# Queries and keys projected once and spread by 0/1 patterns, with six context tiles in the last attention unit

**Trace summary.** The page is one execution under the profiler, slowest core; times in us unless marked ns, Lnnn a source line. Parts: engine busy times, 40 slices in busy tenths (PEclk is TensorE's granted clock), DMA queues, the critical chain, the costliest instruction groups (busy, mean ns, idle before and its releaser), DMA issues.

```text
span 450.2 us, 7833 instructions
## 1 busy us (share of the span) xinstructions
PE 429.6 (95%) x2915; PEld 277.0 (62%) x2915; DVE 355.5 (79%) x625; ACT 313.7 (70%) x571; POOL 155.2 (34%) x168
## 2 busy tenths in 40 slices
PE   8899999999999999999999999999989999999992
PEld 6453444444434344435877887787866868988882
DVE  5998887888999999245799777789799748678756
ACT  3638988888989898889668878877966852332220
POOL 5736035522683554002433444343433520000000
PEclk9999999999999999999999999999999999999997
DMA  7300000000000000003300300000000000000000
GB/s 271 102 1 0 3 2 1 1 1 2 0 1 1 1 2 1 1 1 95 95 0 0 95 1 1 1 0 2 1 0 1 0 0 3 1 0 1 24 1 23
DMA packets 6862, 8.37 MB, mean 19 GB/s; under 512 B 1572, under 2 KB 5160, under 8 KB 6824
## 3 DMA queue, kind: packets, MB, share of 16 engines
q1 hardware_dynamic: 6264, 7.61, 5.3%
q10 hardware_dynamic: 560, 0.26, 0.2%
HBM read 7.35 MB, written 0.52 MB: 17 GB/s over the span
## 4 chain that ended last, share of the span: by engine, by line
PE 75%; DVE 15%; ACT 5%; issue 4%; POOL 1%; POOLq 0%; DVEq 0%; ACTq 0%
PE psum L848 15%; PE psum L834 13%; PE psum L1031 6%; DVE hid L1304 4%; PE psum L929 3%; PE psum L1016 3%; PE psum L1018 3%; PE psum L1017 3%; PE psum L930 3%; PE psum L942 3%; PE psum L931 3%; PE psum L943 3%; PE psum L944 3%; DVE neg_max L1110 3%; PE psum L749 2%
## 5 line engine op out<-in xcount | busy, mean ns | idle before, releaser
L1110 DVE TENSOR_REDUCE neg_max<-psum 128x2 f32<-128x1024 f32 x128 | 149.2, 1220 | 16.4 <-PE psum L803 15.5
L636 ACT ACTIVATE probs<-psum 128x512 f32<-128x512 f32 x256 | 135.1, 597 | 18.1 <-PE psum L834 15.5
L550 POOL TENSOR_TENSOR hid_lo<-hid,hid_hi 128x512 fp32r<-128x512 f32 (+1 forms) x51 | 66.4, 1302 | 117.5 <-ACT hid_hi L650 117.5
L1304 DVE TENSOR_TENSOR hid<-gelu,psum 128x512 f32<-128x512 f32 (+1 forms) x102 | 69.4, 685 | 29.4 <-ACT gelu L666 25.0
L848 PE MATMUL psum<-probs,v_strip 128*32 128x256 f32 x1024 | 81.6, 391 | 2.1 <-ACT o_T L628 1.4
L650 ACT CAST hid_hi<-hid 128x512 fp32r<-128x512 f32 (+1 forms) x102 | 62.8, 616 | 17.1 <-DVE hid L1304 16.2
L666 ACT ACTIVATE gelu<-psum 128x512 f32<-128x512 f32 (+1 forms) x102 | 61.1, 599 | 18.2 <-PE psum L931 17.6
L834 PE MATMUL psum<-q_st,k_st 32*128 32x512 f32 x256 | 72.9, 495 | 0.4 <-ACT full L581 0.4
L834 PEld LDWEIGHTS psum<-q_st,k_st 32*128 32x128 f32 x256 | 32.2, 181 | 51.6 <-ACT probs L636 25.1
L803 PE MATMUL psum<-k_st,q_st 32*128 32x512 f32 x232 | 57.2, 494 | 0.7 <-DVE q_st L1100 0.5
L687 ACT ACTIVATE silu<-psum 128x512 f32<-128x512 f32 x32 | 19.0, 598 | 48.0 <-PE psum L1018 48.0
(11 more groups left out here) (163 smaller groups left out, 651.4 us busy)
## 6 DMA issues: line engine op xcount, KB each, us to landing
ctx_rows<-in_ctx SPq DMA_DIRECT2D x5, 640.0 KB, 8.9
w_rows<-in_L_ffn_w_weight SPq DMA_DIRECT2D x1, 1024.0 KB, 5.8
x_rows<-in_x SPq DMA_DIRECT2D x2, 256.0 KB, 4.2
out<-x_rows SPq DMA_DIRECT2D x2, 256.0 KB, 2.3
wqkv<-in_L_attn_qkv_w ACTq DMA_DIRECT2D x1, 192.0 KB, 3.5
bias_v<-in_L_attn_qkv_b ACTq DMA_DIRECT2D x1, 64.0 KB, 7.1
wproj<-in_L_attn_proj_w SPq DMA_DIRECT2D x1, 64.0 KB, 9.5
bias_p<-in_L_attn_proj_b SPq DMA_DIRECT2D x1, 64.0 KB, 9.8
```

The source lines that it names most:

```text
L550: nc.gpsimd.tensor_tensor(hid_lo[0:rows, k % 4, :], hid[0:rows, k % 3, :], hid_hi[0:rows, k % 4, :].bitcast(f32), ALU.subtract).then_inc(x ...
L636: nc.scalar.activation(probs[:, n % 2, hh, :], bank, ACT.Exp, scale=SCALE).then_inc(score_done, 1)
L1110: V.tensor_reduce(neg_max[:, u, kh, b, 2 * p:2 * (p + 1)], slot.rearrange("p (h k) -> p h k", h=2), axis=AX.X, op=ALU.max, negate=True).th ...
L1304: V.tensor_tensor(hid[0:rows, k % 3, :], gelu[0:rows, k % 2, :], cross_bank(k)[0:rows, :], ALU.mult).then_inc(xa_hid, 1)
```

**Timings so far.**

| what | value |
|---|---|
| time, median of 3 runs | 452.65 us (452.16 to 453.39) |
| profiled execution, time / span | 451.91 / 450.2 us |
| TensorE, VectorE, ScalarE, GpSimd busy | 95%, 79%, 70%, 34% of the span |
| first product of a maximum | 12.13 us |
| first score product on the chain that ended last | 38.32 us |
| last two maxima's products | 178.67 us |
| first product of the cross stage | 204.77 us |
| one row maximum on VectorE (L1110), mean | 1220 ns x128 |
| one exponential on ScalarE (L636), mean | 597 ns x256 |

**Task.**

```python
qkv = x @ qkv_w + qkv_b
q, k, v = ...                       # 16 heads of 8
attn = softmax(einsum('bnhd,bmhd->bhnm', q, k) * scale)
out = einsum('bhnm,bmhd->bnhd', attn, v) @ proj_w + proj_b
x = layernorm(x + out)
x1 = einsum('eth,efh->etf', x, ctx); x2 = x1 (the same context)
x = layernorm(x + einsum('etf,efh->eth', gelu(x1) * x2, ctx))
x = layernorm(x + experts(x))       # top 2 of 8, silu(gate) * up
```

**Change tried.** Queries and keys are each projected by one fp32 product per half of x (four products in all, with 128 plain rows). Bias and split into high and low parts are done once on those: ScalarE writes the high part, VectorE (GpSimd for the last) the low part. A build is then two fp32r products that spread 32 rows of the high and of the low part into the stack by 0/1 patterns, each in its own row group of TensorE, and ScalarE copies the result into the stack; nothing is subtracted afterwards. The copies of the keys for single heads move from ScalarE to GpSimd. Seven context tiles stand ahead of the steps, none in steps 0 to 53, and six at steps 54 to 61, in slots of the maxima and copied by VectorE. GpSimd splits those six columns after the last maxima and their rows during the cross stage.

```diff
-PROLOGUE = {0: ("build", 3), 2: ("build", 4), 4: ("build", 5), 6: ("values", 0), 8: ("context", 0), 9: ("values", 1),
-            11: ("context", 1), 12: ("build", 6), 13: ("context", 2), 15: ("build", 7), 17: ("build", 8), 19: ("build", 9)}
-IN_STEPS = {0: ("build", 10), 1: ("context", 3), 3: ("context", 4), 4: ("context", 5), 5: ("context", 6), 9: ("build", 11),
-            11: ("context", 7), 12: ("context", 8), 13: ("build", 12), 14: ("context", 9), 17: ("context", 10),
-            19: ("build", 13), 20: ("context", 11), 21: ("context", 12), 25: ("build", 14), 29: ("build", 15)}
+PROLOGUE = {0: ("project", 3), 1: ("build", 2), 2: ("values", 0), 4: ("values", 1), 5: ("build", 3), 6: ("context", 0),
+            8: ("context", 1), 9: ("build", 4), 10: ("context", 2), 12: ("context", 3), 13: ("build", 5), 14: ("context", 4),
+            16: ("context", 5), 17: ("build", 6), 18: ("context", 6), 19: ("build", 7)}
+IN_STEPS = {3: ("build", 8), 5: ("build", 9), 9: ("build", 10), 12: ("build", 11), 17: ("build", 12), 20: ("build", 13),
+            25: ("build", 14), 28: ("build", 15)}
+TAIL_CONTEXTS = {54: 7, 55: 8, 57: 9, 59: 10, 60: 11, 61: 12}
...
+            def head_keys(kh):
+                pool.wait_ge(rows_marked, 2)
+                pool.wait_ge(score_done, build_tile(2 * kh) + 1)
+                for hh in (2, 3, 0, 1):
+                    nc.gpsimd.tensor_scalar(k_head[:, hh, halves[kh]], k_st[:, 0, halves[kh]].bitcast(f32), head_rows[:, hh:hh + 1], 1.0,
+                                            ALU.mult, ALU.mult).then_inc(k_head_set, 1)
...
+            split_max(7)
+            for c in range(FIRST_TAIL, CTX_CHUNKS):
+                split_columns(c)
             for k in range(XA):
...
+                if k % 4 == 1 and FIRST_TAIL + k // 4 < CTX_CHUNKS:
+                    split_rows(FIRST_TAIL + k // 4)
...
             def take_build(b):
-                nc.scalar.activation(full[:, b % FULLS, :], bank, ACT.Identity, bias=bias_col[:, g, w:w + 1]).then_inc(score_done, 1)
+                if w:
+                    nc.scalar.activation(k_st[:, g, halves[th]], bank, ACT.Identity, bias=top_rows[:, 0:1]).then_inc(score_done, 1)
+                else:
+                    nc.scalar.copy(q_st[:, g, halves[th]], bank).then_inc(score_done, 1)
...
             def build(b):
-                mm(tile(), w_rep[:, w, GH * g:GH * (g + 1), :, :].rearrange("p h r d -> p (h r d)"), x_T[:, halves[th]],
-                   start=True, stop=True).then_inc(score_ready, 1)
+                bank = tile()
+                rows = slice(ROWS * g, ROWS * (g + 1))
+                mm(bank, patterns[rows, 2 * w, :, :, :].rearrange("p h r d -> p (h r d)"), parts_hi[rows, i, :], start=True, stop=False)
+                mm(bank, patterns[rows, 2 * w + 1, :, :, :].rearrange("p h r d -> p (h r d)"), parts_lo[rows, i, :],
+                   start=False, stop=True).then_inc(score_ready, 1)
...
+                if n in TAIL_CONTEXTS:
+                    context_transposes(TAIL_CONTEXTS[n])
...
             def cross_sum(k):
-                if k == 0:
-                    pe.wait_ge(rows_low, CTX_CHUNKS)
+                if k < XJ and k % 4 == 0:
+                    pe.wait_ge(rows_low, k // 4 + 1)
...
+            for i in range(FIRST_PROJECTIONS):
+                w, _ = PROJECTIONS[i]
+                ve.wait_ge(score_done, i + 1)
+                V.scalar_tensor_tensor(out=parts_lo[:, i, :], in0=score_bank(i), scalar=bias_in[:, w:w + 1],
+                                       in1=parts_hi[:, i, :].bitcast(f32), op0=ALU.add, op1=ALU.subtract).then_inc(low_made, 1)
...
+            def take_tail_context(c):
+                _, col, width = context_chunk(c)
+                slot = vec_slot()
+                V.tensor_copy(ctx_T[:, col:col + width], slot[:, 0:width]).then_inc(vec_free, 1)
```

More of the change, by code:

```diff
@@ L55 @@
 WT_CHUNKS = NE + NE // 2
-FIRST_BUILDS = 3
+PROJECTIONS = ((1, 0), (0, 0), (1, 1), (0, 1))
+FIRST_PROJECTIONS = 3
+FIRST_BUILDS = 2
+FIRST_TILES = FIRST_PROJECTIONS + FIRST_BUILDS
 BUILDS = 4 * NG
-FULLS = 4
 SPLIT_AT = UT + 2
-WIDE_WARM_UP, FIRST_FILL = 4, 4
+WIDE_WARM_UP, FIRST_FILL = 4, (1, 2)
 PROJ = (56, 9)
@@ L122, in tiles_before_step, with tile_of, project_tile, last_build_for @@
     splits = 1 + sum(1 for m in range(n) if m % KB == KB - 1 and m // KB + 1 < UNITS)
-    return FIRST_BUILDS + early + later + splits + GH * n
+    return FIRST_TILES + early + later + splits + GH * n
 def turned_maxima_tile(u):
     if u == 0:
-        return FIRST_BUILDS + sum(1 for t in range(SPLIT_AT) if between_max_tiles(t))
+        return FIRST_TILES + sum(1 for t in range(SPLIT_AT) if between_max_tiles(t))
     return tiles_before_step(KB * u) - GH // 2 - 1
-def context_tile(c):
+def tile_of(what):
     for t in range(UT + LEAD):
-        if between_max_tiles(t) == ("context", c):
-            return FIRST_BUILDS + sum(1 for s in range(t) if between_max_tiles(s)) + (t >= SPLIT_AT)
+        if between_max_tiles(t) == what:
+            return FIRST_TILES + sum(1 for s in range(t) if between_max_tiles(s)) + (t >= SPLIT_AT)
     for n in range(STEPS):
-        if between_scores(n) == ("context", c):
+        if between_scores(n) == what:
             return tiles_before_step(n) + GH // 2
[L143 to L147, removed]
+def project_tile(i):
+    return i if i < FIRST_PROJECTIONS else tile_of(("project", i))
 def build_tile(b):
[L152 to L159, removed]
+    return FIRST_PROJECTIONS + b if b < FIRST_BUILDS else tile_of(("build", b))
+def last_build_for(t):
+    u, i = divmod(t, UT)
+    if u >= NG:
+        return 2 * NG + u
+    return 3 * u + (2 if i >= UT // 2 else 1)
+def tail_job(c):
+    n = [m for m, chunk in TAIL_CONTEXTS.items() if chunk == c][0]
+    attended = sum(1 for u in range(1, UNITS) if KB * u + 2 <= n)
+    first_half = sum(1 for m in (PROJ[0], PROJ[0] + 1, PROJ[0] + 6) if m <= n)
+    return MAX_TILES + attended + first_half + c - FIRST_TAIL
 FOUR_FROM = tiles_before_step(MAX_STEPS)
@@ L228, in build @@
         builds_only = ExitStack()
-        full = sb("full", [P, FULLS, HALF], f32, builds_only)
-        high_v = sb("high_v", [P, HALF], f32r, builds_only)
-        high_p = sb("high_p", [P, HALF], f32r, builds_only)
+        parts_hi = sb("parts_hi", [P, 4, HALF], f32r, builds_only)
+        parts_lo = sb("parts_lo", [P, 4, HALF], f32r, builds_only)
+        full = sb("full", [P, HALF], f32, builds_only)
         wqkv = sb("wqkv", [P, 3 * C], f32, builds_only)
-        w_rep = sb("w_rep", [P, 2, H, 4, D], f32, builds_only)
         x_T = sb("x_T", [P, N], f32, builds_only)
-        bias_col = sb("bias_col", [P, NG, 2], f32, builds_only)
-        low_rows_of = sb("low_rows_of", [P, 2], f32, builds_only)
+        fold = sb("fold", [P, GH, D], f32, builds_only)
         top_rows = sb("top_rows", [P, 1], f32, builds_only)
@@ L343, in build @@
         pre_bias = sem("pre_bias")
-        w_spread = sem("w_spread")
+        x_turned = sem("x_turned")
+        warm_set = sem("warm_set")
+        patterns_clear = sem("patterns_clear")
         rows_marked = sem("rows_marked")
-        x_turned = sem("x_turned")
+        patterns_set = sem("patterns_set")
+        low_made = sem("low_made")
+        late_high = sem("late_high")
+        late_low = sem("late_low")
         x_T_half = [sem(f"x_T_half{n}") for n in range(2)]
-        built_v = sem("built_v")
-        built_p = sem("built_p")
         vec_ready = sem("vec_ready")
@@ L435, in _ @@
             pool.wait_ge(ident_made, 1)
-            nc.gpsimd.memset(ident_rep[:, :, 0, :], 0.0).then_inc(ident_spread, 1)
-            nc.gpsimd.tensor_copy(ident_rep[:, :, 1:4, :], ident[:, :].rearrange("p (h d) -> p h d", d=D).unsqueeze(2)
-                                  .broadcast_to([P, H, 3, D])).then_inc(ident_spread, 1)
+            nc.gpsimd.tensor_copy(full[:, 0:2 * P].rearrange("p (n c) -> p n c", c=P),
+                                  ident[:, :].unsqueeze(1).broadcast_to([P, 2, P])).then_inc(warm_set, 1)
+            nc.gpsimd.memset(patterns[:, :, :, :, :].bitcast(f32), 0.0).then_inc(patterns_clear, 1)
             nc.gpsimd.memset(m_pad[:, :, :].bitcast(f32), 0.0).then_inc(constants_set, 1)
@@ L446, in _, with part_last @@
                                         pattern=[[1, n], [-1, n]], channel_multiplier=0).then_inc(masks_made, 1)
[L448 to L458, removed]
+            def head_keys(kh):
[4 more added lines that the diff above has]
+                                            ALU.mult, ALU.mult).then_inc(k_head_set, 1)
+            def part_last():
+                pool.wait_ge(score_done, project_tile(3) + 1)
+                nc.gpsimd.tensor_copy(parts_hi[:, 3, :], full[:, :]).then_inc(late_high, 1)
+                pool.wait_ge(late_high, 1)
+                nc.gpsimd.tensor_tensor(parts_lo[:, 3, :], full[:, :], parts_hi[:, 3, :].bitcast(f32), ALU.subtract).then_inc(late_low, 1)
             def bias_values(n):
```

(124 more changed lines are left out.)

36 lines of the change are left out of this document (4 added, 32 removed).

**Outcome.** The edit cost 0.94% of the run time.

The changed kernel takes 456.95 us (median of 6, 453.86 to 460.41) where the kernel before took 452.50 on the same chip (451.88 to 453.39): a ratio of 1.0094, 95% interval 1.0052 to 1.0135. The profiled execution took 460.41 us with a span of 458.7, against 451.91 and 450.2.

The account below looks back on a forecast made before the run. TensorE was taken to set the pace in attention steps with an extra tile, every engine but GpSimd running close to full. -8.4 + 1.0 - 0.8 + 2.1 = -6.1 us gave 446.5 us, range 442.5 to 450.0.

Parts of the forecast that it names:

- the price of the new builds: In the attention steps: each pair of single-pass 32-row products takes 0.55 us on TensorE, 4.4 us for eight.
- The work that leaves the steps: Steps up to 53: ten context tiles (6.5 us) and six fp32 builds (6.3) go, eight builds come; TensorE loses 8.4 us.
- given back for VectorE: Attention steps: 1.0 us of the saving does not show, as VectorE's two maxima make a bare step about as long.
- The context tiles: In the attention steps: one context tile adds 0.65 us to a bare step of 2.24 us.
- The fp32 build: In the attention steps: one build of two fp32 passes adds 1.05 us to a bare step.
- Ahead of the steps: Before the attention steps: last fp32 builds no longer stand between maxima and first scores, perhaps 0.8 us won.
- the first maximum was to stay near 12 us: Ahead of the steps: VectorE's first maximum still comes near 12 us.
- The six context tiles in the last unit: Last attention unit, paced by ScalarE: each step with a tile takes 0.35 us more, 2.1 us for six.
- GpSimd's six row splits in the cross stage: Cross stage, strongest way to slower: 1.9 us splits between low parts, each holding sums up 1.3 us, give about 454.3 us.

**Why the prediction was wrong.**

The forecast was 446.5 us, 6.1 below the kernel before; the kernel took 456.95, 4.4 above it. The step that failed is the price of the new builds: the forecast counted them by their length alone, 0.55 us each, and put their effect on TensorE's clock at nothing, without a reason. That clock is the main cause. In the profiled execution it was granted at half, 1.2 GHz, from 34.5 to 62 us, through the end of the work ahead of the steps and most of the first attention unit; a step took 3.48 us there instead of 2.24. With the new builds on 128 rows of TensorE instead of 32, and nothing else of them changed, the half clock shrank from 27.5 us to 3.4 in that region, and the stretch from the first maximum to the end of the first unit took 47.98 us instead of 55.02. So the clock cost at least 7.0 us of that execution, 460.41 us. That is a floor, as the run with wide builds was at half clock for those 3.4 us itself. Two estimates are higher. The 23.7 us from the first score product at 38.27 us to the end of the half clock, at 3.48 us a step instead of 2.24, lose 8.5 us. And the times of the six executions go with their mean clock, from 453.86 us at 0.982 to 460.41 at 0.966; a straight line through them gives about 450 us at the 0.994 of the kernel before, 10.6 less than the profiled execution and 7 less than the median. So with the clock up the changed kernel would take some 450 to 452 us, by estimate: up to 2.5 us less than the kernel before, where 6.1 were forecast.

Which part of the change did it is shown too: with the projections and builds alone, context tiles in their old places, the clock fell at 34 us, the mean clock of all four executions was 0.974 to 0.978, and the kernel took 457.66 us; with the context tiles moved alone the clock stayed up through the attention, the mean was 0.991 to 0.996 in ten executions, and the kernel took 453.74. The Trainium skill says in "TensorE: Matmul & The Clock Gate", "What's actually happening", that the clock is seen in two states, half and full, that half is the default, and that activity of the engine releases it. The traces agree: finer windows show 0.50 or 1.00, and values between where one holds a change.

Step by step:

- The work that leaves the steps was to be worth 8.4 us, of which 1.0 was given back for VectorE. Too much. From the end of the first unit to that of the sixth, at full clock, the change saved 4.2 us, where the same terms give 5.9 for that part (six context tiles at 0.65 and five fp32 builds at 1.05, less six new ones at 0.55), or 4.9 if all that was given back lies there. The context tiles were right, 0.63 each. The fp32 build was mis-sized: a unit with two of them and nothing else took 21.54 us, one without 19.90, so 0.82 each. I had read 1.05 from one step, and later steps make part of that up. The new build was right: 0.54 by the same count, 0.55 forecast.
- Ahead of the steps 0.8 us were to be won, and the first maximum was to stay near 12 us. It came at 13.72 instead of 12.13. Most of that is not the change: in this execution the transposes of x began at 6.02 us instead of 5.31 and took 1.72 us instead of 1.15. With the builds of the kernel before and only the context tiles moved, they began at 6.02 too, and the first maximum came at 13.38; with the new builds and idle products in the steps they began at 5.26, and it came at 12.49. At a like start the longer chain of projection, split, build and copy thus costs 0.3 to 0.4 us, and the slow start some 1.2. VectorE is full with maxima ahead of the steps, so all later maxima are late by as much.
- The six context tiles in the last unit were to cost 2.1 us. Right: 2.25, a step with one taking 2.59 us.
- GpSimd's six row splits in the cross stage stood outside the sum, as the way to slower at 7.8 us. The mechanism is real, the size was not: the first half of the cross stage lasted 2.2 us longer, and with these splits left out of a kernel with seven idle products ahead of the steps it went from 80.1 us to 77.5. It belonged in the sum, at about a third of that price.

The terms close for the profiled executions: +1.6 for the first maximum, -0.4 from there to the end of the first unit if the clock is taken as in the run with the wide builds, +7.0 for the clock, -4.2 in the next five units, +2.25 in the last, +2.2 and +0.1 after it make +8.55; the spans differ by 8.5. How the two terms in the middle share their 6.6 is open: with the clock at 8.5 or 10.6, as estimated above, the stretch to the end of the first unit got 1.9 or 4.0 shorter by the change.

What stays open: why the half clock lasted so differently from one execution to the next (453.86 us at a mean clock of 0.982, 460.41 at 0.966). The kernel with idle products ahead of the steps shows it more strongly: 452.0 us at 0.994, and three executions at 466.8 to 467.3 us at 0.950 and 0.951, none of which was profiled. That the clock fell for the rows used, and not for something else of the builds, is likely but not settled: it rests on one kernel, whose builds also began 3 us later and whose trace still has a short fall at 44 us. Nor does any run show why the start was slow in some traces.

**What to carry to other kernels.**

Products that keep TensorE at full clock may stand where they seem mere overhead. Ahead of making them cheaper, fewer or narrower, look at what the engine does in the next tens of microseconds, and read the granted clock of the profile after by windows before anything else: here 27 us at half clock outweighed all that the change saved. And read the price of a removed tile from whole units with and without it, not from the one step that holds it.

**What the runs showed of the hardware.**

Narrow products can cost the clock although they are no shorter. A 32-row build product has the same columns as a 128-row one and follows its partner after 0.23 to 0.35 us in either form, yet the kernel with the narrow ones lost the clock at 34.5 us and that with the wide ones kept it to 44, in one profile of each.

An fp32 product of 128 columns between the one-pass products of a step is dear: half a step grew from 1.12 us on average to 1.84 us with one. What of it is dear, its rows or its passes, no run shows.

VectorE can stand still behind GpSimd. In the timeline of the changed kernel a VectorE instruction of four elements per row, 0.16 us elsewhere, lasts until GpSimd's subtraction is done:

```profile
197.22 1.28 POOL L494 TENSOR_TENSOR ctx_T_lo<-ctx_T,ctx_T_hi 128x512 fp32r<-128x512 f32 x1
197.25 1.28 DVE L1160 TENSOR_SCALAR norm_s<-mean_var 128x4 f32<-128x4 f32 x1
```

The same fits VectorE's low parts of the cross stage, subtractions of two inputs in SBUF, 760 ns on average with GpSimd's splits beside them and 691 without. The Trainium skill says in "SBUF — State Buffer", "Who interferes with whom", that VectorE shares a pair of ports with GpSimd, which it needs in its two-port modes and for two inputs in SBUF, and that the one that comes second waits for the whole instruction of the other. The two rows above agree: 197.22 + 1.28 = 198.50 and 197.25 + 1.28 = 198.53, though they do not show the mode.
